# Eight-head attention of a four-layer graph net: the matmuls of the weighted values issued for two heads at a time

## What was changed

In the loop over steps the call of `weigh` is left out in even steps, and odd steps call it twice, for the part of the even step and then for their own. The order of the parts, the operands and the number of matmuls stay the same: 30 pairs of calls in the loop. The last group, behind the loop, is untouched; it already has its four calls as two pairs.

```diff
@@ -1373,7 +1373,8 @@
                 if n + 2 < STEPS:
                     scores(n + 2)
                 turn(n)
-                if n >= GROUP:
+                if n >= GROUP and n % 2 == 1:
+                    weigh(n // GROUP - 1, n % GROUP - 1)
                     weigh(n // GROUP - 1, n % GROUP)
                 if g > 0 and h == 5:
                     turn_raw(g - 1)
```

## What the kernel has to compute

```python
nx = _ln(x, ln1_g, ln1_b)
q, k, v = ...                                   # (b, 8 heads, 1024, 32) each
bias = where(adj > 0, 0.1 * adj, -inf)
scores = einsum('bhqd,bhkd->bhqk', q, k) / sqrt(32) + bias
attn = softmax(scores, axis=-1)
out = einsum('bhqk,bhkd->bhqd', attn, v)        # the weighted values
x1 = x + (out.reshape(b, s, d) @ wo + bo)
```

## Where the time went without the edit

| | before |
|---|---|
| median of 3 runs | 523.06 us (522.27 to 523.12) |
| profiled execution, slowest core | span 522.0 us (cores 514.6 to 522.0) |
| TensorE matmul busy | 458.9 us, 88% |
| VectorE busy | 361.9 us, 69% |
| ScalarE busy | 275.7 us, 53% |
| GpSimd busy | 182.5 us, 35% |
| granted TensorE clock, mean of the cores | 0.956 to 0.962 |
| from 75 to 195 us (120 us of the heads' attention): TensorE, VectorE, ScalarE busy | 120.0, 108.9, 105.0 us |
| the 1024 small matmuls of the weighted values | 41.3 us busy |

### One profiled run, no edit

The page is one execution under the profiler, slowest core; times in us unless marked ns, Lnnn a source line. Parts: engine busy times, 40 slices in busy tenths (PEclk is TensorE's granted clock), DMA queues, the critical chain, the costliest instruction groups (busy, mean ns, idle before and its releaser), DMA issues. The chain is left out here.

```text
span 522.0 us, 9669 instructions; the slowest of 8 cores (514.6 to 522.0 us)
## 1 busy us (share of the span) xinstructions
PE 458.9 (88%) x3720; PEld 390.7 (75%) x3720; DVE 361.9 (69%) x729; ACT 275.7 (53%) x469; POOL 182.5 (35%) x280
## 2 busy tenths in 40 slices
PE   1694599999999997789879987699998999999994
PEld 1483477777777775679677987589997899888984
DVE  3863479989898993853915688356886677667773
ACT  4352469888888884541306455144444355444551
POOL 3030033101101110560300177234677058822786
PEclk9996789999999999899999999699999999999999
DMA  6259821011005600100007650400000000000001
GB/s 156 76 115 205 176 60 41 3 41 43 24 20 164 171 3 2 31 1 0 1 0 225 248 174 30 114 9 1 0 1 2 0 2 1 0 1 3 21 21 41
DMA packets 18478, 29.08 MB, mean 56 GB/s; under 512 B 4736, under 2 KB 13568, under 8 KB 18432
## 3 DMA queue, kind: packets, MB, share of 16 engines
q1 hardware_dynamic: 18432, 28.46, 20.1%
HBM read 21.11 MB, written 1.05 MB: 42 GB/s over the span
## 5 line engine op out<-in xcount | busy, mean ns | idle before, releaser
L1404 DVE CUSTOM_DVE_ANT_0 heads_score<-heads_ps_s,bias_bias 128x1024 f32<-128x1024 f32 x64 | 78.1, 1222 | 26.9 <-PE heads_ps_s L1316 26.6
L1262 ACT ACTIVATE heads_prob<-heads_score,heads_row_min 128x1024 f32<-128x1024 f32 x64 | 73.6, 1150 | 24.1 <-DVE heads_row_min L1404 23.0
L1327 PEld LDWEIGHTS heads_ps_t<-ident,heads_prob 128*128 128x128 f32 x512 | 63.2, 147 | 10.0 <-issue 1.2
L1327 PE MATMUL heads_ps_t<-ident,heads_prob 128*128 128x128 f32 x512 | 70.0, 282 | 0.2 <-ACT heads_probT L1268 0.2
L1316 PE MATMUL heads_ps_s<-k_stack,q_stack 96*128 96x512 f32 x128 | 49.4, 471 | 12.5 <-DMA k_stack<-mask 6.6
L374 PE MATMUL att_ps_o<-att_v_hi,att_prob_hi 128*128 128x258 f32 x192 | 56.3, 293 | 3.9 <-DVE att_y L552 2.1
L933 POOL TENSOR_TENSOR bias_bias<-bias_bias,bias_edges 128x1024 f32<-128x1024 f32 x8 | 19.1, 2386 | 110.5 <-DVE bias_bias L919 110.5
L344 ACT ACTIVATE att_prob<-att_ps_t 128x512 f32<-128x512 f32 x48 | 26.1, 596 | 56.1 <-PE att_ps_t L446 55.8
L275 POOL TENSOR_TENSOR att_prob_lo<-att_prob,att_prob_hi 128x256 fp32r<-128x256 f32 x48 | 34.8, 747 | 57.6 <-ACT att_prob_hi L349 57.6
L376 PE MATMUL att_ps_o<-att_v_hi,att_prob_lo 128*128 128x258 f32 x192 | 54.1, 282 | 0.0
L375 PE MATMUL att_ps_o<-att_v_lo,att_prob_hi 128*128 128x258 f32 x192 | 54.1, 282 | 0.0
(11 more groups left out here) (303 smaller groups left out, 1157.3 us busy)
## 6 DMA issues: line engine op xcount, KB each, us to landing
bias_bias<-adj SPq DMA_DIRECT2D x8, 512.0 KB, 3.9
dir_adj_sb<-adj_turned SPq DMA_DIRECT2D x8, 512.0 KB, 4.4
mask<-adj SPq DMA_DIRECT2D x4, 1024.0 KB, 6.0
q_stack<-mask SPq DMA_DIRECT2D x12, 256.0 KB, 5.1
k_stack<-mask SPq DMA_DIRECT2D x12, 256.0 KB, 5.1
mask<-L_gnn_w SPq DMA_DIRECT2D x2, 1024.0 KB, 11.1
x_a<-x SPq DMA_DIRECT2D x4, 256.0 KB, 4.0
out<-x_a SPq DMA_DIRECT2D x8, 128.0 KB, 1.7
```

Source lines behind the costliest of these rows:

```text
L1262: act.activation(prob[n % 2][:], score[n % 3][:], ACT.Exp, bias=row_min[n % 3][:], scale=-1.0, accum_out=sums[g % 3][:, h:h + 1]).then_inc ...
L1327: mm = pe.transpose(ps_t[:, c * P:(c + 1) * P], prob[n % 2][:, c * P:(c + 1) * P], ident[:])
L1404: dve.tensor_tensor_reduce(score[n % 3][:], ps_s[n % 2][:], bias.bias[g % 2][:], 1.0, 3.0e38, ALU.add, ALU.min, row_min[n % 3][:]).then_in ...
```

## Measured

Change in run time: +0.74%.

| | before | after |
|---|---|---|
| median of 6 runs | 522.91 us (522.27 to 524.32) | 527.7 us (525.7 to 530.43) |
| ratio of after to before | | 1.0074, 95% interval 1.0054 to 1.0094 |
| profiled execution, slowest core | span 522.0 us | 525.7 us, span 523.9 us (cores 514.7 to 523.9) |
| ScalarE's first to last copy of finished weighted values (L1274), same on all 8 cores | 117.9 to 118.0 us | 120.5 us |
| one row tile of 8 steps, middle of the stage | 17.97 us | 18.25 us |

By the ratio the change costs 3.9 us (2.8 to 4.9). The ratio leaves out executions in which one die ran at a lower granted clock; the medians hold all of them, which is most of why 527.7 less 522.91 is more.

A forecast was written before the change was run, and what follows sets the result against it. TensorE was taken to set the round, with VectorE close behind; 4.5 us saved if nothing waits was given back as a wait for VectorE, and 1 to 2 us added over the stage, giving 524.5 us, range 519.8 to 529.0.

The forecast's parts named there:

- TensorE sets the round, VectorE is close behind: Eight-head attention: TensorE's group starts add up to the 2.11 us step; VectorE's copy ends 2.60 us after the scores.
- The saving per pair: TensorE's own sum for a pair of steps falls from 4.22 to about 4.07 us, 30 times, if nothing waits.
- a run of 32 in the tail: Existing weighing run of 32 in the tail: 1.01 us from its start to the next matmul, against 2 x 0.58.
- its way to the other side: Strongest counter-case: signal nearly free, turns pass into scores without the gap before weighing; 0.13 us a pair stays, 519.5 us.
- The copy ends 2.60 us after the scores of the light step: VectorE's copy ends at 2.60 us, while the next turns' second half, which overwrites its source, is due at about 2.57.
- a wait in the light step: The saved drain is given back as a wait for VectorE in the step without weighing.
- the forecast 0.13: Wait of the turns' second half for VectorE's copy: due at about 2.57 us, started at 2.7.
- the signal: Passing on the end of VectorE's copy to TensorE's waiting turns takes about 0.1 us.
- A round of 4.2 to 4.3 us, no shorter than before: A pair of steps: second half of turns at 2.7, then 0.5 us of turns and 1.01 of weighing; 4.22 before.
- 1 to 2 us more where VectorE and ScalarE have other work: Steps where they also make bias or residuals: uneven scores leave less slack, adding 1 to 2 us over the stage.
- 524.5 us: Forecast time of the whole kernel, range 519.8 to 529.0 us; slower by over 0.2% given 0.50.

## Afterwards

### Why the direction held and the loss was larger than forecast

The main cause of the measured outcome: calling the small matmuls of the weighted values for two steps in a row (two parts of the same group of four heads) takes this weighing out of every other step, and it was the weighing that covered VectorE's copy of the turned probabilities. In the odd step the second half of the turns (the transposes of the probabilities) waits for that copy, and turns to weighing takes 1.29 us instead of 0.97. When VectorE copies only one of its four turned blocks, its copy takes 0.28 instead of 0.69 us; with this alone changed, the paired kernel goes from 0.74% slower to 1.29% faster than the kernel before, and the unpaired kernel stays at 0.9984 of it (interval 0.996 to 1.0008). With ScalarE's copy cut in the same way a row tile stays at 18.25 us.

Point by point:

- *TensorE sets the round, VectorE is close behind.* Right. The unpaired kernel does not gain from a shorter VectorE copy, and its round is the sum of TensorE's own stretches.
- *The saving per pair, 0.15 us.* Too small. The prediction took it from a run of 32 in the tail, which shows the way out of the small matmuls (1.01 us against twice 0.58). It left the way in out of its sum, and named it only in its way to the other side: turns are followed by scores after 0.80 us, by weighing after 0.97, so that the next scores come 1.34 us after the last ones and not 1.53. Together the two gaps are 0.32 us; a few hundredths are lost elsewhere, and with the short copy a plain pair (one with no other work of VectorE before its take) takes 3.93 us against 4.21 before, both from weighing to weighing and less the 0.2 us of two transposes in between. The Trainium skill, "TensorEngine Tiling (Array Packing)", section Key Properties, says that a change of tiling mode drains TensorE. The trace fits: a cost stands on each side of the 128-by-32 matmuls among 128-by-128 ones, 0.17 us before them and 0.15 behind (0.58 less the 0.43 that 16 more in a row add). No run separates a drain from other costs of the change.
- *The copy ends 2.60 us after the scores of the light step (the one without weighing), and the transposes wait for it.* Right in mechanism. The copy ended 2.59 us after them (140.81 to 143.40), and the turns that wait are those of the odd step, as in the prediction's own times, though it calls this a wait in the light step. The wait was 0.3 us instead of the forecast 0.13, mainly since TensorE came back earlier by the 0.17 left out of the sum; the signal, put at 0.1 us, took 0.04.
- *A round of 4.2 to 4.3 us, no shorter than before.* Right for a plain pair, and by two errors that cancel: the saving and the wait were both put about 0.17 us too low. Since the copy and not TensorE ends the stretch, a plain pair takes 0.02 to 0.04 us more than before.
- *1 to 2 us more where VectorE and ScalarE have other work.* It came out at the upper end, about 1.9 us. Of the 0.28 us that a tile loses, 0.18 lie in the pair behind VectorE's mask, 1.1 us over six tiles; with steps 4 and 5 unpaired again a tile falls from 18.25 to 18.07 us. At the ends of the stage the loss is larger: 0.14 us more in the first full tile, for which no run shows the reason, 0.27 in the last, where VectorE also takes statistics, and 0.43 us in the steps behind it, where ScalarE's copy is waited for by 0.62 us (0.16 before). The plain pairs, which the sum took as even, add about 0.5 us. From ScalarE's first to its last copy of finished weighted values that makes 2.5 us, on all eight cores alike.
- *524.5 us.* The direction and the range held, the size did not: 1.4 us of loss forecast from 523.06 us, 3.9 measured by the ratio. Of these, 2.5 us are the stretch above, and the other 1.4 us are not explained. Behind that stretch nothing changed: it takes 318.1 us after and 318.0 before on the mean of the profiled cores, but scatters by 5 to 6 us from core to core in both. Ahead of it lie four of the 30 pairs. From the first scores to the first of these copies it takes 37.2 us after and 38.6 before on the mean of the profiled cores, in one execution each and with a scatter of 2.8 us after, so the share of these pairs can't be told. Over the executions behind the ratios the mean over the cores is 518.2 us for the kernel before (those beside the experiments) and 520.7 after, and the slowest core's distance from that mean grew by about 1.4 us; no run here says why.

That VectorE's copy would be in time if it stood ahead of the take is only read from the timeline (TensorE is through at 142.40, the copy begins at 142.71). An order of that kind was not tried, and it would hold back the take.

### What to carry to other kernels

Work that one engine does between two uses of a single buffer covers the other engines' copy of that buffer; batching it saves its own overhead and uncovers the copy. Before bunching, write down for the thinned-out step when the buffer is wanted again and when its last reader ends, and take the reader's own queue into account. The Trainium skill, "TensorEngine Tiling (Array Packing)", section PSUM Bottleneck, warns that once tiling has sped TensorE up the copy out of PSUM may become what limits. Here the tiling alone did not bring it that far, as in the order of before a shorter VectorE copy gained nothing; the pairing did, with 0.3 us of gaps saved in a pair and a 0.3 us wait for the copy in their place.

### What the runs showed of the hardware

- Small matmuls of 128 by 32 among full ones cost about 0.17 us on the way in (0.97 us from the turns to them, 0.80 to the scores). A run of 16 takes 0.58 us to the next full matmul and a run of 32 takes 1.01, so 16 more add 0.43 us, and if the first 16 cost as much, 0.15 us is the way out. Other lengths were not run.
- A matmul's weight load that waits for VectorE starts 0.04 us after VectorE's copy ends (143.40 to 143.44), so this hand-over is short beside the 0.3 us wait.
- A copy of 128x128 f32 out of PSUM on VectorE takes 0.28 us, of 128x512 it takes 0.69: a quarter of the data costs two fifths of the time.
